# Two-block network on one core: the transposes of the attention weights gathered, one of their banks shared with the scores, and the norm reordered on VectorE

**Profiler page.** How to read it: one execution, slowest core, us unless ns; L and a number is a source line. 1 busy time by engine, 2 the same in 40 slices (tenths; PEclk the granted TensorE clock), 3 DMA queues, 4 the chain that set the end, 5 groups by cost and what they waited for, 6 DMA issues and landing times. The chain is left out here.

```text
span 1081.5 us, 17296 instructions
## 1 busy us (share of the span) xinstructions
PE 996.4 (92%) x5043; PEld 836.0 (77%) x5043; DVE 800.3 (74%) x1692; ACT 521.6 (48%) x1192; POOL 516.7 (48%) x495
## 2 busy tenths in 40 slices
PE   5788893689999999999999999999999999999986
PEld 4676662568888888788888878888888888888875
DVE  7696974878787868677787868687878787777635
ACT  3555553344544554454545444544455555545522
POOL 2264877365364545354445535463546354433303
PEclk9789997899999999999999999999999999999998
DMA  4044887220000011011001110110011010001022
GB/s 164 1 146 141 307 297 257 77 58 21 30 30 21 20 30 40 13 41 30 21 11 40 31 32 2 49 30 20 21 30 30 21 36 27 6 4 39 10 88 78
DMA packets 34518, 63.50 MB, mean 59 GB/s; under 512 B 4892, under 2 KB 5808, under 8 KB 34424
## 3 DMA queue, kind: packets, MB, share of 16 engines
q1 hardware_dynamic: 31680, 56.08, 16.2%
q0 software_dynamic: 2096, 6.04, 1.9%
q10 hardware_dynamic: 648, 0.23, 0.1%
HBM read 52.09 MB, written 10.24 MB: 58 GB/s over the span
## 5 line engine op out<-in xcount | busy, mean ns | idle before, releaser
L1061 POOL TENSOR_TENSOR ropes<-ropes 128x512 f32<-128x512 f32 x80 | 104.4, 1305 | 232.3 <-DVE ropes L1221 232.3
L1136 ACT ACTIVATE pr<-PS,nmax 128x384 f32<-128x384 f32 x256 | 146.6, 580 | 122.1 <-DVE nmax L1236 122.0
L1148 ACT ACTIVATE pT_hi<-PS 128x512 fp32r<-128x512 f32 x192 | 107.1, 593 | 161.1 <-PE PS L1371 161.1
L1257 DVE TENSOR_TENSOR pT_lo<-PS,pT_hi 128x512 fp32r<-128x512 f32 x192 | 126.8, 688 | 56.4 <-ACT pT_hi L1148 55.0
L62 PE MATMUL PS<-xT_hi,wp_hi 128*128 128x512 f32 x384 | 150.4, 392 | 5.1 <-DVE ropes L1221 3.7
L64 PE MATMUL PS<-xT_hi,wp_lo 128*128 128x512 f32 x384 | 151.3, 394 | 0.2 <-issue 0.2
L63 PE MATMUL PS<-xT_lo,wp_hi 128*128 128x512 f32 x384 | 150.9, 393 | 0.0
L1221 DVE TENSOR_TENSOR ropes<-PS,sin 64x512 f32<-64x512 f32 x160 | 110.2, 689 | 5.0
L1371 PE MATMUL PS<-ident,pr 128*128 128x128 f32 x768 | 106.1, 274 | 6.3 <-issue 5.2
L1371 PEld LDWEIGHTS PS<-ident,pr 128*128 128x128 f32 x768 | 88.5, 140 | 29.2 <-issue 17.9
L62 PE MATMUL PS<-wo_hi,oT_hi 128*128 128x512 f32 x256 | 105.7, 413 | 0.0
(11 more groups left out here) (252 smaller groups left out, 2267.0 us busy)
## 6 DMA issues: line engine op xcount, KB each, us to landing
raw<-in_attn_w SPq DMA_DIRECT2D x80, 256.0 KB, 2.7
raw<-in_expert_w SPq DMA_DIRECT2D x32, 256.0 KB, 5.2
x<-in_expert_w SPq DMA_DIRECT2D x28, 256.0 KB, 4.8
x<-in_x SPq DMA_DIRECT2D x16, 256.0 KB, 4.9
expert_out<-y SPq DMA_DIRECT2D x15, 256.0 KB, 3.8
xn_spill<-xn SPq DMA_DIRECT2D x8, 256.0 KB, 2.6
x_spill<-x SPq DMA_DIRECT2D x8, 256.0 KB, 3.3
x<-x_spill SPq DMA_DIRECT2D x8, 256.0 KB, 5.4
```

The source lines that it names most:

```text
L1061: pool.tensor_tensor(full[m % 2][:, :], full[m % 2][:, :], rot[m % 2][:, :], ALU.add).then_inc(roped, 1)
L1136: act.activation(pr[par][:, h, :], PS[:, SC[h], 0:WIN], ACT.Exp, bias=nmax[par][:, h:h + 1], scale=-1.0, accum_out=rsum[par][:, h:h + 1]). ...
L1148: act.activation(pT[0][:, c, :], PS[:, bank, :], ACT.Copy).then_inc(pT_hi, 1)
L1257: dve.tensor_tensor(pT[1][:, c, :], PS[:, bank, :], f32(pT[0][:, c, :]), ALU.subtract).then_inc(pT_lo, 1)
```

**Timings so far.**

| what | number |
|---|---|
| time, median of 3 runs | 1079.71 us (1078.91 to 1080.23) |
| the profiled execution: span | 1081.5 us |
| TensorE matmuls busy | 996.4 us, 92% |
| TensorE weight loads busy | 836.0 us, 77% |
| VectorE busy | 800.3 us, 74% |
| ScalarE, GpSimd busy | 521.6 us, 516.7 us |
| granted TensorE clock from 260 to 1030 us of the span | 1.00 of full speed |
| TensorE matmuls busy between 760 and 860 us | 99.50 us of 100 |

**Task.**

```python
q = (hidden_states @ Wq.T).reshape(B, S, H, D).transpose(0, 2, 1, 3)     # B 2, S 512, H 32, D 128
k = (hidden_states @ Wk.T).reshape(B, S, KV, D).transpose(0, 2, 1, 3)    # KV 8
v = (hidden_states @ Wv.T).reshape(B, S, KV, D).transpose(0, 2, 1, 3)
q = q * cos + _rotate_half(q) * sin
k = k * cos + _rotate_half(k) * sin
k = jnp.repeat(k, H // KV, axis=1)
v = jnp.repeat(v, H // KV, axis=1)
scores = jnp.einsum('bhqd,bhkd->bhqk', q, k) / jnp.sqrt(jnp.asarray(D, q.dtype))
band = jnp.abs(i - j) < WINDOW                                           # WINDOW 128
scores = jnp.where(band[None, None], -jnp.inf, scores)
attn = jax.nn.softmax(scores, axis=-1)
out = jnp.einsum('bhqk,bhkd->bhqd', attn, v)
out = out.transpose(0, 2, 1, 3).reshape(B, S, H * D)
return out @ Wo.T
```

**Modification.** The twelve transposes of a stage come together, between the second filler and the output projection. Their three chunks have fixed banks 3, 4 and 2, the last of them the score bank of head 2, and they are turned, copied and used in the order 2, 0, 1. The score of head 2 now waits until the low half of the first turned chunk is taken, and the transposes wait once for all three chunks of the stage ahead of them. On VectorE the rotary product is split in its cosine and its sine part, and `inverses` and `norm_last` stand between the two for the first of the two ropes of stages 0 and 1.

```diff
-        SC, TW, OB = (0, 1, 2, 0), 3, 7
+        SC, TW, OB = (0, 1, 2, 0), (3, 4, 2), 7
+        TURN_ORDER = (2, 0, 1)
...
-            def turned_high(gg, pp, i, chunks):
+            def turned_high(gg, pp, i, ns):
                 s = TB * (PP * gg + pp) + i
-                for c in chunks:
-                    bank = turned_bank(pp, i, c)
-                    act.wait_ge(pT_full, (TB - 1) * s + c + 1)
-                    act.activation(pT[0][:, c, :], PS[:, bank, :], ACT.Copy).then_inc(pT_hi, 1)
+                for n in ns:
+                    c = TURN_ORDER[n]
+                    act.wait_ge(pT_full, CHUNKS * s + n + 1)
+                    act.activation(pT[0][:, c, :], PS[:, TW[c], :], ACT.Copy).then_inc(pT_hi, 1)
...
                     if ra is not None:
-                        rope(gg, pp + 1, ra)
+                        rope_cos(gg, pp + 1, ra)
                     if stage_follows:
                         inverses(gg, *following(pp, i), 1)
                         norm_last(gg, *following(pp, i))
+                    if ra is not None:
+                        rope_sin(gg, pp + 1, ra)
                     out_low(gg, pp, i)
                     if rb is not None:
-                        rope(gg, pp + 1, rb)
+                        rope_cos(gg, pp + 1, rb)
+                        rope_sin(gg, pp + 1, rb)
...
+                    if SC[h] == TW[2] and not (isinstance(s, int) and s == 0):
+                        pe.wait_ge(pT_lo, CHUNKS * (s - 1) + 1)
                     mm3(pe, PS[:, SC[h], 0:WIN], [q[:, h, i * P:(i + 1) * P] for q in qT[b]], keys(b, i),
                         True, True).then_inc(sb_full, 1)
...
-            def turn_weights(gg, pp, i, chunks):
+            def turn_weights(gg, pp, i):
                 s, par = TB * (PP * gg + pp) + i, (TB * pp + i) % 2
-                if chunks[0] == 0:
-                    pe.wait_ge(pr_first, 2 * s + 2)
-                    pe.wait_ge(pr_last, 2 * s + 2)
-                for c in chunks:
-                    bank = turned_bank(pp, i, c)
-                    pe.wait_ge(pT_lo, PT0 + (TB - 1) * s + c - 1)
+                pe.wait_ge(pr_first, 2 * s + 2)
+                pe.wait_ge(pr_last, 2 * s + 2)
+                if not (isinstance(s, int) and s == 0):
+                    pe.wait_ge(pT_lo, CHUNKS * s)
+                for c in TURN_ORDER:
                     for h in range(GQ):
-                        ins = pe.transpose(PS[:, bank, h * P:(h + 1) * P], pr[par][:, h, c * P:(c + 1) * P], ident[:, :])
+                        ins = pe.transpose(PS[:, TW[c], h * P:(h + 1) * P], pr[par][:, h, c * P:(c + 1) * P], ident[:, :])
                     ins.then_inc(pT_full, 1)
...
                     if stage_follows:
-                        turn_weights(gg, *following(pp, i), (0, 1))
+                        turn_weights(gg, *following(pp, i))
                     out_project(gg, pp, i)
                     if i == TB - 1 and pair_follows:
                         turn_values(gg, pp + 1)
-                    if stage_follows:
-                        turn_weights(gg, *following(pp, i), (2,))
```

More of the change, by code:

```diff
@@ L940, in block_b @@
         SCALE = float(np.float32(1.0) / np.sqrt(np.float32(DH)))
-        SC, TW, OB = (0, 1, 2, 0), 3, 7
-        WB0, KQ0, PT0, WD0, WF0 = RAW_SLOTS, 2, 2, NT, 1
+        SC, TW, OB = (0, 1, 2, 0), (3, 4, 2), 7
+        TURN_ORDER = (2, 0, 1)
+        WB0, KQ0, WD0, WF0 = RAW_SLOTS, 2, NT, 1
+        CHUNKS = TB - 1
         V_, ALL, FRONT, BACK = NPROJ - 1, range(KD), range(KD // 2), range(KD // 2, KD)
@@ L979, in kq_before @@
             return kq_count(p, j - 2) if j >= 2 else kq_count(p - 1, j + GQ - 1)
-        def turned_bank(pp, i, c):
-            return TW + ((TB - 1) * (TB * pp + i) + c) % 2
         def following(pp, i):
@@ L1209, in _, with rope_cos @@
         def _(dve):
-            dve.sem_inc(pT_lo, PT0)
             dve.sem_inc(kq_lo, KQ0)
             dve.wait_ge(table_in, 32)
-            def rope(gg, pp, j):
+            def rope_cos(gg, pp, j):
                 m, p = (NPROJ - 1) * pp + j, PP * gg + pp
@@ L1219, in rope, with rope_sin @@
                 dve.tensor_tensor(full[m % 2][:, :], PS[:, PJ + j % 2, :], cos[:, :], ALU.mult).then_inc(rope_read, 1)
+            def rope_sin(gg, pp, j):
+                m = (NPROJ - 1) * pp + j
                 for to, at in ((0, HALF), (HALF, 0)):
@@ L1250, in norm_last, with turned_low @@
                                       ALU.mult).then_inc(pr_last, 1)
-            def turned_low(gg, pp, i, chunks):
+            def turned_low(gg, pp, i, ns):
                 s = TB * (PP * gg + pp) + i
-                for c in chunks:
-                    bank = turned_bank(pp, i, c)
-                    dve.wait_ge(pT_hi, (TB - 1) * s + c + 1)
-                    dve.tensor_tensor(pT[1][:, c, :], PS[:, bank, :], f32(pT[0][:, c, :]), ALU.subtract).then_inc(pT_lo, 1)
+                for n in ns:
+                    c = TURN_ORDER[n]
+                    dve.wait_ge(pT_hi, CHUNKS * s + n + 1)
+                    dve.tensor_tensor(pT[1][:, c, :], PS[:, TW[c], :], f32(pT[0][:, c, :]), ALU.subtract).then_inc(pT_lo, 1)
             def out_low(gg, pp, i):
@@ L1294, in _ @@
             for j in range(NPROJ - 1):
-                rope(0, 0, j)
+                rope_cos(0, 0, j)
+                rope_sin(0, 0, j)
                 if 1 <= j < GQ:
@@ L1378, in values @@
                 pe.wait_ge(wo_done, WD0 + s)
-                for c in range(TB - 1):
-                    pe.wait_ge(pT_lo, PT0 + (TB - 1) * s + c + 1)
+                for n, c in enumerate(TURN_ORDER):
+                    pe.wait_ge(pT_lo, CHUNKS * s + n + 1)
                     tile = (i + 1 + c) % TB
-                    ins = mm3(pe, PS[:, OB, :], [x[:, tile, :] for x in v], [x[:, c, :] for x in pT], c == 0, c == TB - 2)
+                    ins = mm3(pe, PS[:, OB, :], [x[:, tile, :] for x in v], [x[:, c, :] for x in pT], n == 0, n == CHUNKS - 1)
                 ins.then_inc(pv_full, 1)
@@ L1426, in _ @@
             wake(pe, PS[:, OB, :], ident, 12)
-            turn_weights(0, 0, 0, (0, 1))
-            turn_weights(0, 0, 0, (2,))
+            turn_weights(0, 0, 0)
             with pe.Fori(0, TURNS - 1) as gg:
```

**Estimate beforehand.** The prediction took TensorE to bound the kernel where the change acts. Its terms, 9.6 us for the wait and 2.5 us for gathering, make about 12 us off 1079.7: 1068.0 us, range 1063.0 to 1075.5.

**Outcome.** Change in run time: -1.1%.

The changed kernel takes 1069.36 us (median of 4 runs, 1068.10 to 1070.06), the kernel before 1079.97 us (median of 4, 1078.91 to 1085.21). The ratio of the runs is 0.9887, with a 95% interval of 0.9859 to 0.9916: 9 to 15 us less (the two medians by themselves give 0.9902). The two profiled executions lie 15.5 us apart (spans of 1066.0 and 1081.5 us), of which 2.1 us fall ahead of the first transposes of the weights (at 229.54 us after and 231.68 before), where both kernels do the same work in the same order.

The account below looks back on a forecast made before the run.

Parts of the forecast that it names:

- The wait and its size: Ahead of the transposes of stages 0 and 1, TensorE waits 0.32 us for the norm; 30 times is 9.6 us.
- The reason of the wait: In stages 0 and 1 sine products delay the norm; ahead of them it is done over a microsecond earlier.
- Gathering the transposes: One change between transposes and matmuls goes; first score matmuls, 25 ns longer than the third, give back 2.5 us.
- VectorE behind the norm: The output's low half and second rope come a little later at most, covered by four more transposes.
- The shared score bank: The bank should be free long before head 2 needs it, and adds nothing.
- The way to a slower kernel: Sines ahead of output's low half delay output projection about 0.5 us in 30 stages, 15 us; 1082.5 us; slower chance 0.07.

**Why the kernel became faster, and where the prediction was right and wrong.**

The main cause: in 30 stages VectorE's norm of heads 2 and 3 (the division of their weights by the row sums) no longer runs beside GpSimd's 1.29 us addition that closes the rotary product, the sum of the rope. Beside it the norm's two instructions took 1.69 us, without it 0.75, so VectorE gains 0.94 us in each of these stages, TensorE's wait ahead of the transposes goes, and 10.3 us leave the steps from stages 0 and 1 in the profiled executions (a step runs from the first matmul of one stage's values to that of the next). That the overlap was the cause is shown: with the order on VectorE as before, and only GpSimd's sum held until the norm was done, the ratio to the kernel before was 0.9887 (0.9837 to 0.9937), as for the whole change.

- **The time.** The prediction was 1068.0 us, from a sum of 12 us; measured were 1069.36 us, 10.6 us less than before. That the size came out is in part luck: 2.5 us of the sum did not come where they were counted, and some 3 us of the profiled difference came at places that the prediction left out.
- **The wait and its size: right.** It put the wait ahead of the transposes of stages 0 and 1 at 0.32 us, in 30 stages, 9.6 us. Measured are 10.3 us, and with the norm moved ahead of the sines alone, the transposes left in their two groups, the steps of these stages were those of the whole change (206.26 and 185.76 us against 206.27 and 185.77).
- **The reason of the wait: wrong on what pays.** The prediction laid the wait on the sine products ahead of the norm alone, and read stage 2, where the norm was in time, as the case without sines. The trace of before also shows the norm at 1.69 us in stage 1 and at 0.75 in stage 2, and the prediction passed over it; these 0.94 us are three times the wait. The wait needed both, the 1.41 us of sines ahead of the norm and the overlap: with the sines ahead and the sum held, the transposes didn't wait, and with the norm first and an overlap put back by another GpSimd sum, they didn't wait either. But in the second case VectorE's lateness reached the score of head 3 in the next stage, and 8.3 of the 10.3 us were gone. The sum on GpSimd waits for the sines, and before it started together with the norm. So the reordering paid because it parts the norm from the sum, more than because it starts the norm sooner.
- **Gathering the transposes: wrong.** The prediction counted 2.5 us for it, from the first score matmul of a head that was 25 ns longer than the third. That excess did fall, from 25 to 8 ns on average, but twelve transposes in a row take 1.24 us where eight and four took 0.79 and 0.36, which takes it back: stage 2, where nothing waits, steps in 11.03 us before and 11.04 after. The change with the sines put back ahead of the norm, gathering alone, measured a ratio of 0.9991 (0.9970 to 1.0013), with stage 2 at 11.04 us.
- **VectorE behind the norm: wrong in sign.** The prediction let the low half of the output come a little later at most. It came earlier: it started 0.24 us after the last filler matmul's start before (614.93 against 614.69 us) and 0.43 us ahead of it after (605.11 against 605.54), since the same work stands ahead of it and the norm in it is shorter. With the overlap put back it did come later, 0.49 us after that start (610.62 against 610.13).
- **The shared score bank: right.** Using the score bank of head 2 for one of the turned chunks adds no wait; stage 2 steps as before, and no wait of TensorE on the low half of a turned chunk is left in the loop.
- **The way to a slower kernel** (the output projection waiting for its low half behind the sines) did not come about, as this low half came earlier.
- **What was not foreseen.** The gathering paid outside the steady stages. Ahead of the loop 1.2 us go, where the last four transposes waited for a bank: from the first transposes of the weights to the first values it is 7.39 us before, 6.20 after and 6.19 with the gathering alone. The step into the last pair, which has no projections of a following pair as fillers, falls from 12.04 to 11.60 us, in all three kernels with gathered transposes and in none of the three with two groups. And about 2 us go at the passes round the loop, which is not settled: the two steps with a pass sum to 30.2 us before and 28.3 after, and over all six kernels to between 29.1 and 30.2 with two groups and between 28.3 and 28.7 with the transposes gathered. That points at the gathering, but the spread within the first kind (1.1 us) is as large as the distance between the two means, and no run tests it by itself.

The Trainium skill, in SBUF — State Buffer, section "Who interferes with whom", says that VectorE and GpSimd share one pair of ports, that `tensor_scalar` can enter a mode that takes the pair, and that whoever issues first keeps it for the whole instruction while the other fully blocks. The trace agrees: the sum ran from 613.16 to 614.45 us; of the norm's two instructions, which take 0.40 us and more by themselves, the first, at 613.31, took 1.36, and both were done at 615.00. Where the norm started first and another GpSimd sum 0.25 us behind it (607.48 and 607.73 us), its second instruction was held for 1.26 us, 1.67 us in all.

**What to carry to other kernels.**

Compare the duration of one instruction between two stages before asking what stands ahead of it: the same pair of instructions at 0.75 and 1.69 us pointed here to a neighbour on another engine, and no wait in the profile did, because the blocked engine counts as busy. A reordering on one engine also moves what follows from it on others; here it was enough to hold the neighbour. When a late engine is freed of one wait, follow its lateness to the next one.

**What the runs showed of the hardware.**

A VectorE instruction that GpSimd holds up appears as a longer instruction, not as idle time: 1.36 us instead of 0.40, with no entry among VectorE's waits. And a run of 128x128 transposes costs 0.09 to 0.10 us for each and some 0.08 to 0.09 us more in the first matmul behind it (0.31 us from the first to the second matmul of the output projection, where the others step by 0.23), but gathering the runs saved nothing in a stage, because the four transposes that ran alone had cost 0.36 us and not 0.45.
